# Graph network: attention residual from kept source rows, default copy at 2.3 pairs a step, later store wait, no step counter

## What was changed

Four edits. The semaphore `pool_steps`, which GpSimd raised before each indirect DMA and nothing waits for, is gone. Layer 1's block waits at its end for the stores of `values[1]` alone; those of `values[2]` are awaited by layer 2's first scatter, and layer 2's weights are loaded after the fourth transpose of the layer. In attention the gathered source rows stay in ten slots instead of four and are the residual's operand, so the third gather and its buffer are gone. The default copy takes 2.3 pairs a step instead of 2.5, the first scatter is placed at step 18.9 instead of 17, the ring of results has nine slots instead of eight, and the scratch buffer of the squares one instead of two.

```diff
--- before.py
+++ after.py
@@ -148,7 +148,6 @@
         first_layer = ctx.enter_context(ExitStack())
         w_self_whole = sb("w_self_whole", [P, DC, D], F32, first_layer)
 
-        pool_steps = sem("pool_steps")
         rows_in = sem("rows_in")
         whole_weight_in = sem("whole_weight_in")
         weight_landed = sem("weight_landed")
@@ -327,7 +326,6 @@
 
                 def scatter_records(t):
                     pool.wait_ge(rank_summed.sem, rank_summed.upto(t))
-                    pool.sem_inc(pool_steps, 1)
                     nc.gpsimd.indirect_dma_start(
                         records, bass.IndirectOffsetOnAxis(ap=rank_idx[:, t.offset:t.offset + 1], axis=0),
                         rec[:, t.offset, :], None).then_inc(scattered.sem(t), 16)
@@ -588,7 +586,7 @@
             def squares(act, t):
 
                 act.wait_ge(y_ready.sem, y_ready.upto(t))
-                nc.scalar.activation(junk[:, t.half, :], y(t), ACT.Square, bias=column(t, SUM), scale=-float(D),
+                nc.scalar.activation(junk[:, t.offset % junk.shape[1], :], y(t), ACT.Square, bias=column(t, SUM), scale=-float(D),
                                      accum_out=column(t, SQUARES)).then_inc(norm.squares.sem, 1)
 
             def std(act, t):
@@ -617,17 +615,18 @@
             steps = dict(mean=mean, squares=squares, std=std, rstd=rstd, shift=shift, apply=apply)
             return lambda name, eng: lambda t: steps[name](eng, t)
 
-        def gather_rows(to, x_dram, indices, t, landed):
-            nc.gpsimd.sem_inc(pool_steps, 1)
-            nc.gpsimd.indirect_dma_start(to[:, landed.place(t), :], None, x_dram,
+        def gather_rows(to, x_dram, indices, t, landed, slots=UNROLL):
+            nc.gpsimd.indirect_dma_start(to[:, t.offset % slots, :], None, x_dram,
                                          bass.IndirectOffsetOnAxis(ap=indices[:, t.offset:t.offset + 1], axis=0))\
                 .then_inc(landed.sem(t), 16)
 
-        def scatter_step(norm, done, y_dram):
+        def scatter_step(norm, done, y_dram, defaults_stored):
 
             def scatter(t):
+                if not t.has(1):
+                    for s, v in defaults_stored:
+                        nc.gpsimd.wait_ge(s, v)
                 nc.gpsimd.wait_ge(norm.applied.sem, norm.applied.upto(t))
-                nc.gpsimd.sem_inc(pool_steps, 1)
                 nc.gpsimd.indirect_dma_start(
                     y_dram, bass.IndirectOffsetOnAxis(ap=last_idx[:, t.offset:t.offset + 1], axis=0),
                     done[:, t.slot, :], None, bounds_check=N - 1, oob_is_err=False).then_inc(rows_scattered.sem(t), 16)
@@ -672,7 +671,7 @@
 
                 norm = norm_steps(norm_outer, lambda t: y[:, t.slot, :], y_done, stats, junk,
                                   lambda t: rows[:, t.slot, :], rows_free)
-                scatter = scatter_step(norm_outer, rows, y_dram)
+                scatter = scatter_step(norm_outer, rows, y_dram, stored_twice.used(0))
             weights = WeightSplit(ph, jobs)
             late_weights = WeightSplit(ph, late_jobs, sem("late_weight_landed")) if late_jobs else None
             def sync(sp):
@@ -700,6 +699,8 @@
                         load_first(sp)
 
                 if to_nodes:
+
+                    sp.wait_ge(turned.sem, turned.all(UNROLL))
                     load_weights(Tile(0))
                 else:
                     in_steps(ET, [(0, store), (0, load_weights), (8, prefetch)])
@@ -938,7 +939,7 @@
                         weights.load(sp)
 
                 in_steps(NT, [(0, load_next), (3, load_weights), (7, store)])
-                for ring in stores:
+                for ring in stores[:1]:
                     for s, v in ring.used(NT):
                         sp.wait_ge(s, v)
 
@@ -1156,7 +1156,7 @@
 
             WIDE = UNROLL * P
             TERMS = UNROLL * HEADS
-            VALUES, DONE = 6, 8
+            SOURCES, VALUES, DONE = 10, 6, 9
 
 
 
@@ -1168,7 +1168,7 @@
             assert STARTS[-1] == ET and ET >= 32
 
             with ExitStack() as ph:
-                e = [sb(f"e_{side}", [P, UNROLL, D], F32, ph) for side in ("src", "dst")]
+                e = [sb("e_src", [P, SOURCES, D], F32, ph), sb("e_dst", [P, UNROLL, D], F32, ph)]
                 hi = [sb(f"hi_{side}", [P, 2, DC, P], F32R, ph) for side in ("src", "dst")]
                 lo = [sb(f"lo_{side}", [P, 2, DC, P], F32R, ph) for side in ("src", "dst")]
                 pair = sb("pair", [P, UNROLL, 2, D], F32, ph)
@@ -1196,10 +1196,9 @@
                 shrunk = sb("shrunk", [P, D], F32, ph)
                 total_hi = sb("total_hi", [P, D], F32R, ph)
                 total_lo = sb("total_lo", [P, D], F32R, ph)
-                own_rows = sb("own_rows", [P, UNROLL, D], F32, ph)
                 y = sb("y3", [P, UNROLL, D], F32, ph)
                 rows = sb("rows3", [P, DONE, D], F32, ph)
-                junk = sb("junk3", [P, 2, D], F32, ph)
+                junk = sb("junk3", [P, 1, D], F32, ph)
                 stats = sb("stats3", [P, UNROLL, STATS], F32, ph)
 
                 turned_bank = [pb(f"pt_{side}", [P, DC, P], F32, ph) for side in ("src", "dst")]
@@ -1239,7 +1238,6 @@
                 carry_shrunk = Count(sem("carry_shrunk"))
                 total_high_done, total_low_done = node_high_done, node_low_done
                 divided = Count(sem("divided"))
-                own_landed = node_gathered
                 out_scattered = Slots([sem(f"out_scattered{k}") for k in range(DONE)])
                 in_pair_low, in_pair_high = Count(sem("pair_first_scaled")), Count(sem("pair_second_scaled"))
 
@@ -1291,7 +1289,7 @@
                     return t + 5.0 if t < ET - 7 else own_at(t - UNROLL) + .1
 
                 def scatter_at(t):
-                    return after(own_at, 2.6, .25)(t) if t > 14 else 17 + t / 2
+                    return after(own_at, 2.6, .25)(t) if t > 16 else 18.9 + t / 2
 
                 def by_heads(ap):
                     return ap.rearrange("p (h f) -> p h f", h=HEADS)
@@ -1301,7 +1299,7 @@
 
                 def pairs_of(t):
 
-                    return [Tile(n) for n in range(5 * t.offset // 2, min(5 * (t.offset + 1) // 2, ET))]
+                    return [Tile(n) for n in range(23 * t.offset // 10, min(23 * (t.offset + 1) // 10, ET))]
 
                 def rows_free(act, t):
                     if t.has(DONE):
@@ -1360,7 +1358,9 @@
                     def gather(t):
                         if t.has(UNROLL):
                             pool.wait_ge(turned.sem, turned.upto(t, UNROLL))
-                        gather_rows(e[0], x_dram, src_idx, t, landed[0])
+                        if t.has(SOURCES):
+                            pool.wait_ge(y_done.sem, y_done.upto(t, SOURCES))
+                        gather_rows(e[0], x_dram, src_idx, t, landed[0], SOURCES)
                         gather_rows(e[1], x_dram, dst_idx, t, landed[1])
 
                     def ev_low(t):
@@ -1370,24 +1370,17 @@
                         nc.gpsimd.tensor_tensor(ev_lo[:, t.half, :], ev[:], ev_hi[:, t.half, :].bitcast(F32),
                                                 ALU.subtract).then_inc(ev_low_done.sem, 1)
 
-                    def gather_own(t):
-                        if t.has(UNROLL):
-                            pool.wait_ge(y_done.sem, y_done.upto(t, UNROLL))
-                        gather_rows(own_rows, x_dram, src_idx, t, own_landed)
-
                     def scatter(t):
                         if not t.has(1):
                             for s, v in out_stored.used(ET):
                                 pool.wait_ge(s, v)
                         pool.wait_ge(norm_outer.applied.sem, norm_outer.applied.upto(t))
-                        pool.sem_inc(pool_steps, 1)
                         nc.gpsimd.indirect_dma_start(
                             y_dram, bass.IndirectOffsetOnAxis(ap=last_idx[:, t.offset:t.offset + 1], axis=0),
                             rows[:, t.offset % DONE, :], None, bounds_check=N - 1, oob_is_err=False)\
                             .then_inc(out_scattered.sem(t), 16)
 
                     in_steps(ET, [(0, gather), (after(weigh_at, .05, .04), ev_low),
-                                  (tail(7.0, *(weigh_at(t) - .4 for t in range(ET - 7, ET))), gather_own),
                                   (scatter_at, scatter)])
 
                 @block.scalar
@@ -1593,9 +1586,8 @@
 
                     def residual(t):
                         dve.wait_ge(divided.sem, divided.upto(t))
-                        dve.wait_ge(own_landed.sem(t), own_landed.landed(t))
                         nc.vector.scalar_tensor_tensor(
-                            y[:, t.slot, :], y[:, t.slot, :], 1.0, own_rows[:, t.slot, :], ALU.mult, ALU.add,
+                            y[:, t.slot, :], y[:, t.slot, :], 1.0, e[0][:, t.offset % SOURCES, :], ALU.mult, ALU.add,
                             accum_out=stats[:, t.slot, SUM:SUM + 1]).then_inc(y_done.sem, 1)
 
```

(3 more changed lines are left out.)

## The computation

```python
edge_index = jnp.stack([src, dst])
x = _layernorm(x + _L0_gnn_ref(x, edge_index, ...), axis=-1)
x = _layernorm(x + _L1_gnn_ref(x, edge_index, ...), axis=-1)
# layer 2: agg = segment_sum(x[dst] * edge_weight[:, None], src); out = agg @ weight.T
x = _layernorm(x + _L2_gnn_ref(x, edge_weight, L2_gnn_weight, src, dst), axis=-1)
# layer 3:
q, k, v = jnp.split(x @ W, [512, 1024], axis=-1)      # q * 64 ** -0.5, 8 heads of 64
aw = jnp.einsum('ehf,ehf->eh', q[src], k[dst])
e = jnp.exp(aw - segment_max(aw, src)[src])
alpha = e / segment_sum(e, src)[src]
out = segment_sum(alpha[:, :, None] * v[dst], src)
x = _layernorm(x + out, axis=-1)
```

## Baseline

| | before |
|---|---|
| median of three runs | 1608.89 us (1607.45 to 1609.93) |
| time of the profiled execution | 1608.63 us |
| its span | 1606.8 us |
| PE busy | 1396.8 us (87%) |
| DVE busy | 1210.5 us (75%) |
| ACT busy | 888.2 us (55%) |
| POOL busy | 785.9 us (49%) |
| DMA, mean over the span | 334.18 MB, 208 GB/s |
| PE busy, 1300 to 1500 us | 198.62 of 200 us |

### Profiler output for the unedited kernel

How to read it: one execution, slowest core, us unless ns; L and a number is a source line. 1 busy time by engine, 2 the same in 40 slices (tenths; PEclk the granted TensorE clock), 3 DMA queues, 4 the chain that set the end, 5 groups by cost and what they waited for, 6 DMA issues and landing times. The chain is left out here.

```text
span 1606.8 us, 22653 instructions
## 1 busy us (share of the span) xinstructions
PE 1396.8 (87%) x6034; PEld 1022.2 (64%) x6034; DVE 1210.5 (75%) x3319; ACT 888.2 (55%) x1993; POOL 785.9 (49%) x765
## 2 busy tenths in 40 slices
PE   1639999999999699999999949885899899999973
PEld 1328884444444488778878837663777688888861
DVE  8959886999999698677767748775367787777765
ACT  2202214777777312188888848775346665555554
POOL 2753216666665332155555547776223366555543
PEclk9969999999999799999999979998899999999995
DMA  3037547899997555489999965554988864333321
GB/s 117 3 102 242 176 133 236 282 314 312 310 307 263 173 191 165 150 283 327 327 318 327 329 207 171 182 180 135 320 288 298 279 220 123 108 98 98 100 78 47
DMA packets 155059, 334.18 MB, mean 208 GB/s; under 512 B 21408, under 2 KB 26568, under 8 KB 154676
## 3 DMA queue, kind: packets, MB, share of 16 engines
q1 hardware_dynamic: 112212, 201.74, 36.1%
q0 software_dynamic: 42720, 130.99, 26.8%
HBM read 213.59 MB, written 123.98 MB: 210 GB/s over the span
## 5 line engine op out<-in xcount | busy, mean ns | idle before, releaser
L1085 PE MATMUL pp_n<-w_self_whole,xt 128*128 128x512 f32 x632 | 272.8, 593 | 4.9 <-DVE y_outer L1043 4.8
L1085 PEld LDWEIGHTS pp_n<-w_self_whole,xt 128*128 128x128 f32 x632 | 119.8, 190 | 157.3 <-issue 157.0
L737 ACT ACTIVATE edge_hi<-sums 128x512 fp32r<-128x512 f32 x120 | 75.3, 628 | 227.0 <-DVE sums L770 224.0
L642 PE MATMUL pp_e<-w_hi,edge_hi 128*128 128x512 f32 x480 | 199.8, 416 | 0.1
L622 POOL DMA_INDIRECT g<-neigh_rows,node_idx x158 | 153.3, 970 | 87.9 <-DMA neigh_rows<-rows 51.9
L642 PE MATMUL pp_e<-w_hi,edge_lo 128*128 128x512 f32 x480 | 190.1, 396 | 0.0
L642 PE MATMUL pp_e<-w_lo,edge_hi 128*128 128x512 f32 x480 | 189.1, 394 | 0.0
L770 DVE TENSOR_TENSOR_SCAN sums<-same_run,sums,pt_e 128x128 f32<-128x128 bf16 x468 | 185.7, 460 | 0.2
L1015 DVE TENSOR_TENSOR pp_n<-pp_n,g 128x512 f32<-128x512 f32 x158 | 109.7, 694 | 56.2 <-PE pp_n L642 43.3
L1370 POOL TENSOR_TENSOR ev_lo<-ev,ev_hi 128x512 fp32r<-128x512 f32 x40 | 51.6, 1290 | 190.9 <-ACT ev_hi L1433 184.0
L822 PE MATMUL pt_e<-ident,e 128*128 128x128 f32 x480 | 78.9, 291 | 65.3 <-ACT e L730 37.0
(11 more groups left out here) (214 smaller groups left out, 3678.1 us busy)
## 6 DMA issues: line engine op xcount, KB each, us to landing
values<-done SPq DMA_DIRECT2D x234, 256.0 KB, 4.7
neigh_rows<-rows SPq DMA_DIRECT2D x80, 256.0 KB, 2.0
xt<-in_x_turned SPq DMA_DIRECT2D x79, 256.0 KB, 5.6
x<-in_x SPq DMA_DIRECT2D x78, 256.0 KB, 4.9
x<-values SPq DMA_DIRECT2D x78, 256.0 KB, 4.0
pair<-values SPq DMA_DIRECT2D x39, 512.0 KB, 6.4
out_x<-pair SPq DMA_DIRECT2D x39, 512.0 KB, 7.4
w_stage<-in_L_gnn_W SPq DMA_DIRECT2D x3, 1024.0 KB, 5.5
```

Source lines behind the costliest of these rows:

```text
L642: last = nc.tensor.matmul(bank, a[:, c, :], w[slot][:, c, w_cols], start=(c == 0 and a is hi and w is w_hi), stop=(c == DC - 1 and a is lo))
L737: nc.scalar.activation(hi[:, t.slot], sums[:, t.slot], ACT.Copy).then_inc(high_done.sem, 1)
L1085: last = nc.tensor.matmul(bank(t), xt[:, t.slot, c, :], w_self_whole[:, c, :], start=c == 0, stop=c == DC - 1)
```

## Expected

The prediction took DMA to bound attention while it copies the default rows, and TensorE afterwards. It summed 9 us there and 3.3 us in layer 2 to 12.3, giving 1597 us (1596.6), range 1588 to 1605.

## On the chip

Change in run time: -0.59%.

The changed kernel took 1599.32 us (1596.75 to 1601.06, five runs) against 1608.89 for the kernel before (1607.45 to 1610.38, five runs): a ratio of 0.9941, with a 95% interval of 0.9926 to 0.9956. The profiled execution took 1599.32 us, its span is 1597.3 us (before 1608.63 and 1606.8).

A forecast was written before the change was run, and what follows sets the result against it.

The forecast's parts named there:

- the sign: Whole kernel: faster by over 0.2% with chance 0.88, within 0.2% 0.07, slower 0.05.
- Attention is held up by DMA while it copies the default rows: Attention's first twelve steps: 132.35 us would take 123.5 at TensorE's later pace; 9 us expected back.
- Copying 2.3 pairs a step instead of 2.5: Attention's copy: with the third gather dropped, a step moves about 3.0 MB, not 3.5, taking 9.9 us, under TensorE's 10.3.
- The copy ends some microseconds earlier: Attention's default copy: some 51 MB instead of 52.5 at 302 GB/s, so 169 us instead of 174.
- Layer 2 starts 3.3 us sooner: Layer 2's start: loading weights after the fourth transpose cuts first gather to first scaling from 7.0 to 3.7 us.
- the moved store wait: End of layer 1's block: the wait is short, under 1 us, because another engine closes that barrier.
- The step counter: GpSimd's step counters: removing them gains 0, since GpSimd isn't the bottleneck.
- The way to slower: Attention, steps 18.9 to 19.0: if the copy hasn't ended, GpSimd and ScalarE stall some 10 us each, ending near 1614 us.

The follow-up runs named there:

- the kept rows alone: Kernel before, with attention's source rows kept in ten slots, no third gather and one squares buffer, still 2.5 pairs a step: 1597.77 us against 1606.56, ratio 0.9942.
- the slower copy alone: Kernel before, with 2.3 default pairs a step, first scatter at step 18.9, nine result slots, one squares buffer, third gather kept: 1607.71 us, ratio 1.0000.

## Afterwards

### Why the prediction had the sign and the range right, and two of its terms wrong

The forecast was 1597 us by a gain of 12.3; 9.6 us were measured (1608.89 to 1599.32), inside the range of 1588 to 1605. The main cause of the gain is that attention no longer gathers the source rows a third time. Put alone into the kernel before, that took 1597.77 us against 1606.56, a ratio of 0.9942 (0.9923 to 0.9961), the same as the whole change with 0.9941. It pays in two places, and the forecast had seen one.

- **Attention is held up by DMA while it copies the default rows, and 9 us come back there.** The mechanism was right, the size too large. Score n is VectorE's reduction in attention step n. In the two traces the stretch from attention's first gather to score 20, where TensorE bounds again, fell from 242.8 to 237.6 us, by 5.2. Over all traces, four kernels with the third gather need 239.9 to 243.1 us for it and four without it 235.3 to 238.4, on average 5.1 less. The failing step was to price the stretch by scores 0 to 12 alone. They did come 7.7 us closer, but scores 12 to 20 went from 82.3 to 88.2 us.
- **Copying 2.3 pairs a step instead of 2.5 is part of what brings the 9 us, as each step then fits under TensorE's pace.** Wrong. That part alone took 1607.71 us against 1606.56 on the same chip, ratio 1.0000 (0.9984 to 1.0015): scores 0 to 12 gained 6.4 us and scores 12 to 20 lost 10. The same default rows have to pass before the copy ends. With the kept rows alone, at 2.5 pairs, nothing was given back after score 12 (82.3 us), and TensorE had no wait over 0.3 us between 1285 and 1330 us; at 2.3 pairs it waited there for VectorE, 3.7 us in the changed kernel, just behind late loads of pairs. From attention's first gather to score 20 the kept rows alone took 235.3 us and the three kernels with both 236.8 to 238.4, so the lower rate seems to have cost some 2 us; there is one trace of the former. The forecast's bytes were too large as well: for 3.5 and 3.0 MB a step the DMA rates between scores 0 and 12 give 3.25 (295 GB/s over 132.35 us) and 2.90 (279 GB/s over 124.69 us).
- **The copy ends some microseconds earlier.** It didn't: the last full pair's store is issued at 1298.9 us instead of 1296.9, 181.4 us after attention's first gather instead of 179.1, and the traffic between 1126 and 1300 us fell from 302 to 289 GB/s. The sum had taken 302 GB/s as a rate that the engines would keep at a lower demand. At 2.5 pairs they nearly did: with the kept rows alone they moved 299 GB/s from 1126 to 1290 us (before the change 301 from 1126 to 1296), and that store came 171.8 us after the first gather, 7.3 sooner than before. The removed bytes do end the copy earlier, and 2.3 pairs a step put it off again.
- **Layer 2 starts 3.3 us sooner without weights beside its first gather, and the moved store wait is worth under 1 us.** Right. First gather to first scaling fell from 7.0 to 3.4 us, and 172.6 to 173.1 us pass up to attention's first gather in four kernels with this part against 175.7 to 176.4 in four without. The weights beside it were two loads of 1024 KB, 2 MB and not the forecast's 3. GpSimd's idle time before that gather didn't change (7.72 and 7.66 us); GpSimd's own drain of 7.6 us fills it, so it is GpSimd that closes this barrier. The times of the kernel with this part alone, ratio 0.9996 (0.9978 to 1.0014), are too wide to show it.
- **The step counter counts for 0.** Right: without it alone, ratio 1.0008 (0.9992 to 1.0024).
- **The way to slower: GpSimd waits at its first scatter for the default stores and ScalarE for the scatter, some 10 us each.** It occurred in part, with waits of 5.7 and 7.1 us. It wasn't what cost the time: with the last pair copied a step earlier ScalarE's wait was gone, and the kernel still took 1598.14 us against 1606.56, ratio 0.9941, and scores 12 to 20 still 89.4.
- **A term was missing.** The forecast counted nothing for the block's end, which shrank by 4.1 us: from the last scatter's issue to the end 7.5 us before, 3.5 after. What the other engines wait for there is GpSimd's drain, 7.5 and 3.5 us long. With forty gathers that nothing reads put into the changed kernel, the last of them 69 us before the end, the end was 8.0 us again, the drain 7.7, and the time 1603.61 us against 1610.32 for the kernel before in the same measurement, ratio 0.9967 (0.9952 to 0.9982), while the steps took what they had. The traces of all eight kernels agree: with 160 indirect DMAs in attention the last scatter is issued 7.4 to 8.0 us before the end, with 120 of them 3.4 to 3.5.

So 5.1 us of contention, 4.1 us at the end and 3 us in layer 2 make 12.2, by chance the forecast's sum. Against them stand 2.5 us lost ahead of layer 2's first gather (941.9 us before, 944.4 after), which bring it to 9.7, beside 9.6 measured. Their place is known and their cause is not. Layer 1's node steps took 250.0 to 252.3 us in five traces and 254.5 to 256.5 in the three of kernels with the whole change. In two of these three, the changed kernel's own among them, the third node step alone took 7.2 and 7.4 us, in the six other traces 3.9 to 5.1; the rest are single delays of about 1 us at varying steps. The counter alone does not do it (251.8 us). What does was not tried, and three traces don't exclude chance.

The Trainium skill, in "DMA: Bandwidth & Descriptors", section "SWDGE vs HWDGE vs iDMA", says that DMAs issued from GpSimd and from SyncE use the same 16 engines, which take turns between their queues. By that rule a gather taken from GpSimd's queue speeds up the default rows on SyncE's, and the traces agree: the median time for a pair to land fell from 6.4 to 5.9 us, for a store of one from 7.4 to 6.7. With the kept rows alone it was 6.0 and 6.8 us, with the slower copy alone 6.8 and 7.6. Over all eight traces only the stores part cleanly, 7.1 to 7.6 us with the third gather and 6.5 to 6.9 without.

### What to carry to other kernels

In a stretch that bytes bound, taking bytes out shortened it here; spreading them over more steps only moved the wait, and the steps in which it used to stand looked faster. Measure from a point before the stretch to one behind it where another engine surely bounds, and put each part of a compound change alone into the old kernel before crediting it. Look at the time between the last useful instruction and the end of the span as well: here it held over two fifths of the gain.

### What the runs showed of the hardware that I had not expected

GpSimd's drain at the end of attention's block took 7.4 to 7.7 us after 160 indirect DMAs of the block and 3.4 to 3.5 us after 120, in eight kernels, even where the additional forty had landed long before and nothing read them. In layer 2's block, also with 120 indirect DMAs, it took 4.3 to 4.4 us; at the end of layer 1's, with 79 gathers and 40 before them, 7.6. So the number in a block is not the whole rule, and what the drain does in that time stays open.

Forty gathers of 256 KB cost nothing that the traces show while they ran beside a TensorE busy for 158.9 of 160 us (scores 20 to 39: 212.5 us with and without them).
